# Cross attention: low score products as pairs of 64-row products, and the value projection placed after the value products

## What was changed

DM is gone. In chunks 1 and 3 of the keys CM now has its high part in rows 64 to 127 and its low part in rows 0 to 63, and QD fills all 128 rows, twice the same 64. For chunks c and c+1 the product of QD with the high part uses rows 0 to 63 for the one and rows 64 to 127 for the other, one right after the other, into two PSUM banks. In layer 0 the mask goes in by one-row products with a row of ones, at rows 0, 32, 64 and 96. The padding keys are copies of the last key instead of a large constant. NA gets a column of ones between high and low parts (a second one of zeros keeps the width even), so the value products also form the sums of the exponentials; the reciprocal follows them, and the sums taken by ScalarE's exponentials and their addition are gone. The projection of block n-3 moves from behind chunk 1 to behind the value products, and US has two buffers.

```diff
+ONE = CC
+LOW = CC + 2
+NW = LOW + CC
...
-            for n in ("A", "BL", "CM", "DM"):
+            for n in ("A", "BL", "CM"):
                 g[n] = sb(n, [P, 2, KP], F32R)
-            g["NA"] = sb("NA", [P, 2, KT, 2 * CC], F32R)
+            g["NA"] = sb("NA", [P, 2, KT, NW], F32R)
+            g["MR"], g["one"] = sb("MR", [P, 2, CH], F32R), sb("one", [P, P], F32R)
             g["raw_in"] = sb("raw_in", [P, 2, KP])
-            g["mask"] = sb("mask", [DH + 1, KP], U8)
+            g["mask"] = sb("mask", [P, CH], U8)
...
+    def load_mask(self, sp, b, done):
+
+        for c in range(4):
+            sp.dma_start(self.g["mask"][32 * c:32 * c + 1, :], self.a["mask"][b:b + 1, c * CH:(c + 1) * CH]).then_inc(done, 16)
+
+    def mask_row(self, pool, s, masked):
+
+        for c in range(4):
+            row = slice(32 * c, 32 * c + 1)
+            pool.tensor_scalar(self.g["MR"][row, s, :], self.g["mask"][row, :], -MASKED, MASKED, ALU.mult, ALU.add).then_inc(masked, 1)
+
+    def lower_channels(self, pool, s, odd):
+
+        g, rows = self.g, slice(0, DH) if odd else slice(DH, P)
+        part = lambda x: x.rearrange("p (c o k) -> p c o k", o=2, k=CH)[:, :, odd, :]
+        return pool.tensor_tensor(part(g["CM"][rows, s, :]), part(g["raw_in"][rows, 1, :]), part(raw(g["CM"][rows, s, :])), ALU.subtract)
...
-        elif i == 2:
-            ins = act.activation(g["DM"][0:DH, s, :], x[0:DH, 1, :], ACT.Copy)
         else:
-            src, high, _ = self.context_part(i, s)
+            src, high, _ = self.context_part(i + 1, s)
...
+            elif i < 3:
+                if i == 1:
+                    pool.wait_ge(a_step, a0 + 2)
+                elif layer == 0:
+                    pool.wait_ge(mask_in, 64 * (b - b0 + 1))
+                    self.mask_row(pool, s, masked)
+                    pool.wait_ge(masked, 4 * (b - b0 + 1))
+                ins = self.lower_channels(pool, s, i - 1)
...
+                    pool.memset(raw(g["one"][:, :]), 1.0).then_inc(ones_made, 1)
                     for s in range(2):
-                        pool.memset(raw(DM[DH:DH + 1, s, :]), 0.0).then_inc(ones_made, 1)
-                    pool.wait_ge(ones_made, 4)
-                    for s in range(2):
-                        pool.memset(raw(DM[DH:DH + 1, s, S2:KP]), BIG).then_inc(ones_made, 1)
-                    pool.wait_ge(ones_made, 6)
+                        pool.memset(raw(g["NA"][:, s, :, ONE:ONE + 1]), 1.0).then_inc(ones_made, 1)
+                        pool.memset(raw(g["NA"][:, s, :, ONE + 1:LOW]), 0.0).then_inc(ones_made, 1)
...
-                if j == 1 and n >= 3 and projected(n - 3):
-                    ring.append(("v", n - 3, 0))
+            if n >= 3 and projected(n - 3):
+                ring.append(("v", n - 3, 0))
...
-                    if n >= 1 and c % 2 == 0:
+                    if b >= 1 and j == 0 and c == 0:
+                        pe.wait_ge(a_step, 4 * (b - 1) + 2)
+                        pe.wait_ge(p_step, 5 * (b - 1) + 3)
+                    QA, QL, QC, QD = (g[x][:, b, j, :] if j < PAIRS else g[x + "0"][:, b, :] for x in ("QA", "QL", "QC", "QD"))
+
+                    def part(c, q, k, start, stop):
+                        return pe.matmul(bank[c][0:r, 0:CH], q, k, start=start, stop=stop)
+
+                    def whole(c, start, stop):
+                        keys = slice(c * CH, (c + 1) * CH)
+                        part(c, QA, A[:, s, keys], start, False)
+                        part(c, QL, A[:, s, keys], False, False)
+                        part(c, QA, BL[:, s, keys], False, False)
+                        return part(c, QC, CM[:, s, keys], False, stop)
+
+                    if c % 2 == 1:
+                        whole(c, False, True).then_inc(sc_ready, 1)
+                        return
+                    if n >= 1:
                         pe.wait_ge(exped, 2 * (n - 1) + c // 2 + 1)
-                    if b >= 1 and j == 0 and c == 0:
-                        pe.wait_ge(a_step, 5 * (b - 1) + 3)
-                        pe.wait_ge(p_step, 5 * (b - 1) + 3)
-                    keys = slice(c * CH, (c + 1) * CH)
-                    q = [g[x][:, b, j, :] if j < PAIRS else g[x + "0"][:, b, :] for x in ("QA", "QL", "QC", "QD")]
-                    parts = [(q[3][0:DH + 1], DM[0:DH + 1, s, keys]), (q[0], A[:, s, keys]), (q[1], A[:, s, keys]),
-                             (q[0], BL[:, s, keys]), (q[2], CM[:, s, keys])]
-                    for i, (x, k) in enumerate(parts):
-                        last = pe.matmul(bank[c][0:r, 0:CH], x, k, start=(i == 0), stop=(i == len(parts) - 1))
-                    last.then_inc(sc_ready, 1)
+                    whole(c, True, False)
+                    if layer == 0:
+                        for i in range(2):
+                            row = slice(32 * (c + i), 32 * (c + i) + 1)
+                            part(c + i, g["one"][row, 0:r], MR[row, s, :], i == 1, False)
+                    for i in range(2):
+                        half = slice(i * DH, (i + 1) * DH)
+                        last = part(c + i, QD[half], CM[half, s, (c + i) * CH:(c + i + 1) * CH], i == 1 and layer == 1, i == 0)
+                        if i == 0:
+                            last.then_inc(sc_ready, 1)
...
-                        pe.matmul(J[0:r, 0:2 * CC], TH[0:k, t * r:(t + 1) * r], NA[0:k, b % 2, t, :], start=(t == 0), stop=False)
-                        last = pe.matmul(J[0:r, 0:CC], TL[0:k, t * r:(t + 1) * r], NA[0:k, b % 2, t, 0:CC], start=False, stop=(t == KT - 1))
+                        pe.matmul(J[0:r, 0:NW], TH[0:k, t * r:(t + 1) * r], NA[0:k, b % 2, t, :], start=(t == 0), stop=False)
+                        last = pe.matmul(J[0:r, 0:LOW], TL[0:k, t * r:(t + 1) * r], NA[0:k, b % 2, t, 0:LOW], start=False, stop=(t == KT - 1))
...
-                        if c == 1 and n >= 3 and projected(n - 3):
-                            project(n - 3)
                     if 1 <= n <= N:
                         values(n - 1)
+                    if n >= 3 and projected(n - 3):
+                        project(n - 3)
...
-                            act.wait_ge(r_ready, n - 1)
                         for hf in range(2):
                             act.activation(PR[0:r, n % 2, 2 * hf * CH:2 * (hf + 1) * CH].rearrange("p (c k) -> p c k", c=2),
-                                           SBK[0:r, 2 * hf:2 * hf + 2, 0:CH], ACT.Exp, bias=mneg[0:r, n % 2:n % 2 + 1], scale=-1.0,
-                                           accum_out=sums[0:r, n % 2, hf:hf + 1]).then_inc(exped, 1)
+                                           SBK[0:r, 2 * hf:2 * hf + 2, 0:CH], ACT.Exp, bias=mneg[0:r, n % 2:n % 2 + 1], scale=-1.0).then_inc(exped, 1)
                     if 1 <= n <= N:
                         m, r = n - 1, rows(n - 1)
-                        act.wait_ge(pv_ready, m + 1)
                         act.wait_ge(r_ready, m + 1)
                         if m >= 1:
                             act.wait_ge(u_ready, m)
-                        act.activation(UL[0:r, :], UB[m % 2][0:r, CC:2 * CC], ACT.Copy, scale=rec[0:r, m % 2:m % 2 + 1]).then_inc(u_scaled, 1)
+                        act.activation(UL[0:r, :], UB[m % 2][0:r, LOW:NW], ACT.Copy, scale=rec[0:r, m % 2:m % 2 + 1]).then_inc(u_scaled, 1)
...
-                        link(dve.tensor_tensor(rec[0:r, m % 2:m % 2 + 1], sums[0:r, m % 2, 0:1], sums[0:r, m % 2, 1:2], ALU.add))
-                        dve.reciprocal(rec[0:r, m % 2:m % 2 + 1], rec[0:r, m % 2:m % 2 + 1]).then_inc(r_ready, 1)
-                    if n >= 3 and projected(n - 3):
-                        take_values(n - 3)
-                    if 1 <= n <= N:
                         lower(m, 2)
                     if n < N:
                         least(n, 1)
@@ -1231,12 +1246,17 @@
                         dve.tensor_reduce(mneg[0:rows(n), n % 2:n % 2 + 1], mx[0:rows(n), n % 2, :], AX.X, ALU.min).then_inc(m_ready, 1)
                     if 1 <= n <= N:
                         lower(m, 3)
+                    if n >= 3 and projected(n - 3):
+                        take_values(n - 3)
+                    if 1 <= n <= N:
+                        dve.wait_ge(pv_ready, m + 1)
+                        dve.reciprocal(rec[0:r, m % 2:m % 2 + 1], UB[m % 2][0:r, ONE:ONE + 1]).then_inc(r_ready, 1)
                         dve.wait_ge(u_scaled, m + 1)
                         dve.wait_ge(r_ready, m + 1)
-                        if m >= 1:
-                            dve.wait_ge(ring_ready, place[("u", m - 1, 0)] + 1)
-                        dve.scalar_tensor_tensor(US[0:r, 0:CC], UB[m % 2][0:r, 0:CC], rec[0:r, m % 2:m % 2 + 1], UL[0:r, :], ALU.mult, ALU.add)
-                        dve.scalar_tensor_tensor(US[0:r, CC:2 * P], UB[m % 2][0:r, P:CC], rec[0:r, m % 2:m % 2 + 1], UL[0:r, P:CC], ALU.mult, ALU.add).then_inc(u_ready, 1)
+                        if m >= 2:
+                            dve.wait_ge(ring_ready, place[("u", m - 2, 0)] + 1)
```

(84 more changed lines are left out.)

18 lines of the change are left out of this document (7 added, 11 removed).

## What the kernel has to compute

```python
# layer 0: 8 heads of 64, with a mask on the keys
q = (x @ W_q).reshape(b, n, 8, 64)
k = (context @ W_k).reshape(b, j, 8, 64)
v = (context @ W_v).reshape(b, j, 8, 64)
sim = einsum('bihd,bjhd->bhij', q, k) * 64 ** -0.5
sim = where(mask[:, None, None, :], sim, -finfo.max)
attn = softmax(sim)
x = x + einsum('bhij,bjhd->bihd', attn, v).reshape(b, n, 512) @ W_o + b_o
# layer 1: 16 heads of 64, the same without a mask
```

## Where the time went without the edit

| | before |
|---|---|
| time, median of 3 runs | 946.41 us (941.04 to 946.98) |
| profiled execution | 949.9 us |
| its span, slowest core | 948.2 us (cores 922.3 to 948.2) |
| mean granted TensorE clock, slowest core | 0.899 |
| TensorE matmuls busy | 781.2 us (82%) |
| VectorE / ScalarE / GpSimd busy | 523.0 / 474.0 / 291.5 us |
| DM products (QD), all | 208, 89.9 us, mean 432 ns |
| exponentials, all | 104, 95.9 us |
| key blocks | layer 0 about 225 to 425 us, layer 1 about 550 to 700 and 755 to 910 us |

### One profiled run, no edit

The page is one execution under the profiler, slowest core; times in us unless marked ns, Lnnn a source line. Parts: engine busy times, 40 slices in busy tenths (PEclk is TensorE's granted clock), DMA queues, the critical chain, the costliest instruction groups (busy, mean ns, idle before and its releaser), DMA issues. The chain is left out here.

```text
span 948.2 us, 13942 instructions; the slowest of 8 cores (922.3 to 948.2 us)
## 1 busy us (share of the span) xinstructions
PE 781.2 (82%) x4910; PEld 705.4 (74%) x4910; DVE 523.0 (55%) x1298; ACT 474.0 (50%) x913; POOL 291.5 (31%) x173
## 2 busy tenths in 40 slices
PE   1699999745999999995563599999996699999957
PEld 1678888644989898974433489999886699999955
DVE  4637888645645455554463445555544555555544
ACT  2455777354646464532102665656643466565431
POOL 0665987143505051000302441432320233141000
PEclk9799999955999999996775589999997899999987
DMA  8004567062212110001305322212102231212120
GB/s 233 1 18 160 167 219 233 23 195 93 90 35 90 36 55 1 1 1 24 110 1 144 125 72 71 90 64 96 56 1 94 74 120 55 70 55 58 33 90 11
DMA packets 42958, 75.09 MB, mean 79 GB/s; under 512 B 3973, under 2 KB 32138, under 8 KB 42890
## 3 DMA queue, kind: packets, MB, share of 16 engines
q1 hardware_dynamic: 42890, 74.21, 25.0%
HBM read 69.74 MB, written 4.46 MB: 78 GB/s over the span
## 5 line engine op out<-in xcount | busy, mean ns | idle before, releaser
L1086 PE MATMUL banks<-NA,TH 128*128 128x384 f32 (+2 forms) x676 | 200.3, 363 | 0.0
L1087 PE MATMUL banks<-NA,TL 128*128 128x192 f32 (+2 forms) x676 | 170.1, 252 | 0.0
L1131 ACT ACTIVATE TH<-banks 128x512 fp32r<-128x512 f32 (+1 forms) x208 | 101.8, 491 | 135.8 <-PE banks L1072 135.2
L1191 DVE TENSOR_TENSOR TL<-banks,TH 128x512 fp32r<-128x512 f32 (+1 forms) x208 | 115.0, 554 | 93.3 <-ACT TH L1131 92.9
L1161 ACT ACTIVATE PR<-banks,mneg 128x804 f32<-128x804 f32 (+1 forms) x104 | 95.9, 928 | 81.7 <-DVE mneg L1231 81.7
L1086 PEld LDWEIGHTS banks<-NA,TH 128*128 128x128 f32 (+2 forms) x676 | 122.3, 181 | 6.1
L1087 PEld LDWEIGHTS banks<-NA,TL 128*128 128x128 f32 (+2 forms) x676 | 124.4, 184 | 0.0
L1196 DVE TENSOR_REDUCE mx<-banks 128x2 f32<-128x804 f32 (+1 forms) x104 | 102.5, 985 | 24.5 <-PE banks L1057 24.5
L1057 PE MATMUL banks<-DM,QD 65*128 65x402 f32 (+1 forms) x208 | 89.9, 432 | 25.5 <-PEq L97 18.5
L1072 PE MATMUL banks<-ident,PR 128*128 128x128 f32 (+2 forms) x676 | 107.0, 271 | 4.2 <-DVE UT L1243 2.9
L1238 DVE SCALAR_TENSOR_TENSOR US<-banks,rec,UL 128x192 f32<-128x192 f32 (+1 forms) x52 | 21.7, 417 | 134.9 <-ACT UL L1170 134.9
(11 more groups left out here) (254 smaller groups left out, 1566.8 us busy)
## 6 DMA issues: line engine op xcount, KB each, us to landing
raw_in<-in_ctxA SPq DMA_DIRECT2D x12, 804.0 KB, 4.4
raw_in<-in_ctxC SPq DMA_DIRECT2D x12, 804.0 KB, 4.4
first<-in_w_in SPq DMA_DIRECT2D x16, 512.0 KB, 5.6
second<-in_w_out1T SPq DMA_DIRECT2D x16, 512.0 KB, 6.6
raw_in<-in_ctxN SPq DMA_DIRECT2D x12, 672.0 KB, 4.0
raw_in<-in_ctxN SPq DMA_DIRECT2D x12, 576.0 KB, 3.7
we<-wep SPq DMA_DIRECT2D x16, 256.0 KB, 7.1
NA<-we SPq DMA_DIRECT2D x16, 256.0 KB, 4.5
```

The lines of the kernel that those rows point to most:

```text
L1086: pe.matmul(J[0:r, 0:2 * CC], TH[0:k, t * r:(t + 1) * r], NA[0:k, b % 2, t, :], start=(t == 0), stop=False)
L1087: last = pe.matmul(J[0:r, 0:CC], TL[0:k, t * r:(t + 1) * r], NA[0:k, b % 2, t, 0:CC], start=False, stop=(t == KT - 1))
L1131: act.activation(TH[0:k, t0 * r:t1 * r], TB[i % 2][0:k, 0:(t1 - t0) * r], ACT.Copy).then_inc(high, 1)
L1191: dve.tensor_tensor(TL[0:k, t0 * r:t1 * r], TB[i % 2][0:k, 0:(t1 - t0) * r], raw(TH[0:k, t0 * r:t1 * r]), ALU.subtract).then_inc(low, 1)
```

## Forecast, written ahead of the run

The prediction took TensorE to set the pace and summed 946.4 - 10 (64-row pairs) + 11 (mask) + 1 (columns) - 9 (projection) = 939 us; as pairs might overlap better, likeliest 938, range 925 to 949.

## Measured

The kernel now needs 2.1% more time.

The changed kernel took 967.36 us (median of 4 runs, lowest 965.82) against 946.69 us: ratio 1.0207, 95% interval 1.0132 to 1.0282. The forecast was 938 us, range 925 to 949.

The account below looks back on a forecast made before the run.

Parts of the forecast that it names:

- What bounds it: Layer 1's key blocks: TensorE sets the pace, busy 29.10 of 30 us, so only shortening its list or waits counts.
- The 64-row pair: Scores of key blocks: a pair takes 0.27 us in place of two products' 0.37; 104 pairs save 10 us.
- The mask: Layer 0's scores: 40 more pairs of one-row products at about 0.27 us each, 11 us added.
- The projection's move: From mid-block to behind the value products, where all of TL is ready: 9 of 9.7 us waiting regained.
- The added columns: Four extra columns in each of 676 key tiles add about 1 us.
- The late reciprocal: Behind the value products: chain over UL, US, UT about 1.3 us longer, covered by some 2 us of TensorE scores.
- The way to the other side: Layout changes drain TensorE: pair 0.40 us, mask 16 us, half the projection's gain lost; about 961 us; over 1% slower 0.08.

## Afterwards

### Why the prediction was wrong

The main cause of the slowdown is that the small-row products (the 64-row pairs and the mask's one-row pairs) cost TensorE more than the products that they replaced, and TensorE's list sets the time. With both kinds taken away (full products for the low part, the mask left out) the changed kernel ran at 0.988 of the time before, so the two together cost 3.2% (31 us). How they share it depends on which goes first, as each pays part of the other's change of layout in layer 0. Beside the 64-row pairs the mask's pairs cost 1.6% (15 us: 1.0207 against 1.0044), without them 2.2% (21 us: 1.0105 against 0.9882). The 64-row pairs cost 1.0% (10 us) more than full products beside the mask's pairs and 1.6% (15 us) without them. The intervals of these ratios are 0.3 to 0.8% to either side, so the sum is clear of them and its split is rough. The traces bear the sum out: against the kernel with neither kind, layer 0's steady blocks took 14.3 us more, layer 1's 6.5 us more and layer 0's first blocks 6.7 us more.

- **What bounds it: right.** TensorE was busy for 29.86 of 30 us at full clock after the change, and what was taken out of its list or added to it moved the usual block of layer 1 as expected: 9.90 us became 9.59 with full products in place of the pairs, and 10.27 with every pair issued twice. Only one block in four did not follow.
- **The 64-row pair, forecast at 0.27 us in place of 0.37: wrong in sign.** From the last product ahead of the pair to the next chunk it is 1.06 to 1.07 us, against 0.92 with two 128-row products, so a lone pair costs 0.52 us in all. The two products do run at once: they start 3 ns apart, and issuing each pair twice added only 0.18 us per pair. The rest, about 0.33 us, is the way into the other layout and out of it: 0.08 before the pair, 0.20 behind it, 0.05 in the transposes. On both ways the weight load started only with its own product, where between full products it starts 0.18 us ahead. The forecast took 0.30 us a pair from three pairs in a row in self attention, where the way in and out is shared by three. Even there the last pair took 0.33 us up to the next full product (100.57 to 100.90 us). That row does not carry over to one pair by itself. "TensorEngine Tiling (Array Packing)" of the Trainium skill, section Key Properties, says that changing the tiling mode drains TensorE; the traces agree, with 0.33 us around a lone pair. "TensorE: Matmul & The Clock Gate", Part 3 of the Trainium skill, has products on different row groups starting about 4 ns apart; the 3 ns between the two starts agree.
- **The mask, forecast at 11 us: too small.** It cost 15 us beside the 64-row pairs, and 21 us where it alone brought the change of layout. A one-row pair takes the queue 0.38 us at full clock, as the 64-row pair behind it is in yet another layout (0.68 us a block, 11.5 us over 17 steady blocks of layer 0). The first blocks run at the half clock, where the pair takes 0.63 us, and with the mask's products the clock rose for good later (15.9 to 18.5 us into the stage on the eight cores, 3.5 to 15.4 us without them): the head lost about 4 us by the medians of eight cores, and 7 us where full products stood in place of the 64-row pairs. The work before was free, a 65th row in a product that was needed anyway.
- **The projection's move, forecast at 9 us: right in kind, half in size.** Done alone in the kernel before, it gave 1.7% (16 to 17 us): 930.4 us. The forecast took the profile's idle time before the projection, 9.7 us. But that is counted from the modelled end of the transposes: in a block where it says 0.57 us, the projection started 1.17 us behind transposes that take the queue for 0.36, a gap of 0.81. Counted so, the gaps of the 43 blocks in which the projection stood behind four transposes add up to 20.4 us. Steady periods fell by 0.31 us in layer 0 and 0.57 in layer 1, 20 us in all.
- **The added columns, forecast at 1 us: right.** With them, and with no small-row product, the usual block of layer 1 took 9.60 us; in the kernel before with the projection moved it took 9.57. That is 1 to 2 us over the 52 blocks.
- **The late reciprocal, forecast as harmless: wrong, as far as the rows show.** The sums came from the value products, so UL (ScalarE's scaled copy of a value product) waited 1.59 us for VectorE's copies and reciprocal. With no small-row products the changed kernel still had a block of 10.3 us in every four of layer 1 and ends of 48.4 us, where the kernel before with the projection moved had neither (9.57 and 39.2; by the medians of eight cores the ends are 49.7 and 41.3). Together that is 5 us by the ratios (0.9882 against 0.983) and 9 by the medians (939.1 against 930.4). With the projection and its copies put back behind the second chunk of scores UL waited 0.55 us and the ends fell from 49.1 to 43.5. The forecast compared this chain with the block at its lightest, not with the one in which ScalarE also makes two copies of 1.55 us, and did not look at the ends, where no scores hide it. No run moved the reciprocal alone.
- **The sum.** The forecast set the 64-row pairs at -10, the mask at +11, the columns at +1 and the projection at -9. The runs put -16 for the projection, +5 to +9 for what came with the late reciprocal (the columns in it), and +31 for the two kinds of small-row products together: 967 to 971 us, where 967.4 was measured. As the same runs give the terms, this is no separate proof.

The way to the other side that the prediction named, pairs that drain TensorE, at 961 us, was the right mechanism and had the mask (16 us) and the late reciprocal (half of the projection's gain lost) near their size; only the pair was priced at 0.40 us instead of 0.52. A time slower by over 1% had been given a chance of 0.08.

### What to carry to other kernels

Two small-row products on different rows of the array overlap, but a change to another layout cost about 0.33 us around them at full clock, so a lone pair of 402 columns was dearer than two full products. By an estimate from the same numbers (0.33 once, then 0.18 to 0.19 a pair against 0.37) two pairs in a row would about break even, and more would gain. The alternative is to fill the rows with something useful, as the spare 65th row carried the mask for nothing. Price a moved wait by start-to-start distances in the queue, not by the idle time of modelled ends. And before a chain is called harmless, hold it against the heaviest block and the draining steps, not the usual one.

### What the runs showed of the hardware

- A product with one row takes the same time as one with 64: pairs of either took 0.38 us to the next layout at full clock and 0.63 us at the half clock.
- The way in and out does not grow with the number of products in a layout: four 64-row products took 0.56 us where two took 0.38.
- The weights of a 402-column product were loaded about 0.18 us ahead of it between full products, and so were those of the second of two 64-row pairs in a row. Across a change of layout they were not: there the load started within 3 ns of its product.
- The granted clock rose for good later when layer 0's first blocks held the mask's one-row products: 15.9 to 18.5 us into the stage on eight cores, against 3.5 to 15.4 without them.
